# Four chained cross-attention layers: slot 0's steps reordered, loads moved to SyncE's queue, another end of the program

### What does this kernel compute?

```python
# layer 0
q = heads(hidden_states @ W_q); k_t = heads(text_ehs @ W_k); v_t = heads(text_ehs @ W_v)
scores_t = jnp.einsum('bhsd,bhtd->bhst', q, k_t) * attn_scale
probs_t = jax.nn.softmax(scores_t, axis=-1)
text_out = jnp.einsum('bhst,bhtd->bhsd', probs_t, v_t)
attn_scores = jnp.einsum('bhsd,bhnd->bhsn', q, k_ip) * attn_scale
qsem = jnp.einsum('bhst,bte->bhse', probs_t, text_ehs)
sem = jnp.einsum('bhse,bne->bhsn', _l2norm(qsem), _l2norm(ip_ehs))
probs_ip = jax.nn.softmax(attn_scores + SEM_SCALE * sem, axis=-1)
probs_ip = probs_ip * spatial_mask[None, None, :, None]
out = (text_out + IP_SCALE * ip_out) @ W_out + b_out + residual
...
# layer 1: text and image keys, each with its own softmax; the image scores
# get a term from a softmax over all columns; masked by spatial_mask
# layer 2: out_text = _attend(q, k, v, sm_scale); out_ip = _attend(q, k_ip, v_ip, sm_scale)
# layer 3: four segments of keys (77, 4, 4 and 171), each with its own softmax
out = _merge(h_txt) + SCALE_OBJ * _merge(h_obj) + SCALE_OTH * _merge(h_oth) + SCALE_IP * _merge(h_ip)
out = (out @ to_out_w + to_out_b + residual) / RESCALE
```

### What was edited?

In slot 0 ACT's exponentials by row come at the head of a step, the turned rows and their copies come behind the text product and the squares, each of batch 0's remaining units of scores gets a step of its own, and batch 1's units go to the end of the steps. The fixed banks are 3 for the former and 2 for the latter. VIP and VW move from slot 0 to slot 1. Of the loads that ACT issued, those of batch 1 now stand behind the first hop's square root and the others are issued by SyncE (SP). At the end, the last hops may also use banks 2 and 3, the last quad of heads uses bank 7, DVE makes the last sums over segments in place of POOL, and PE multiplies zeros at two places of slot 16.

```diff
 NPARTS = 3
 COPIES = {"K": [slice(0, 3), slice(3, 5), slice(5, 6)], "Q": [slice(1, 6, 2), slice(0, 5, 4), slice(2, 3)]}
-CONSTANTS = 6
+CONSTANTS, LATE_CONSTANTS = 2, 4
...
@@ -105,37 +105,45 @@
 DIRECT = 2
-def quad_units(a, j, order=(0, 1, 2, 3)):
-    return [(a, j, u) for u in order]
+def quad_units(a, j):
+    return [(a, j, u) for u in range(4)]
 def first_units():
     own = [quad_units(0, j) for j in range(QUADS)]
-    second = [unit for j in range(QUADS) for unit in quad_units(1, j, (1, 0, 3, 2))]
+    second = [unit for j in range(QUADS) for unit in quad_units(1, j)]
     third = [unit for j in range(QUADS) for unit in quad_units(2, j)]
     fourth = [unit for j in range(3) for unit in quad_units(3, j)]
     table = {-1: {h: [] for h in range(H)}, 0: {h: [] for h in range(H)}, 1: {h: [] for h in range(H)}}
+    late = {h: [] for h in range(H)}
     for j in range(DIRECT):
         table[-1][4 + 4 * j] = own[j][:2]
         table[-1][5 + 4 * j] = own[j][2:]
-    for j in range(DIRECT, QUADS):
-        for step, units in enumerate((own[j][:1], own[j][1:2], own[j][2:])):
-            table[0][4 * j - 4 + step] = units
-    for h, count in ((8, 1), (9, 1), (11, 2), (12, 1), (13, 1), (15, 2), (16, 2), (17, 2), (18, 2), (19, 2)):
-        table[0][h] = table[0][h] + [second.pop(0) for _ in range(count)]
+    for h in range(4, 16):
+        table[0][h] = [own[h // 4 + 1][h % 4]]
+    for h in range(8, 20):
+        if h >= 16:
+            table[0][h] = [second.pop(0)]
+        late[h] = [second.pop(0)]
     for h in range(2):
         table[1][h] = [second.pop(0) for _ in range(2)]
     for h in range(2, 12):
         table[1][h] = [third.pop(0) for _ in range(2)]
     for h in (12, 13, 14, 16, 17, 18):
         table[1][h] = [fourth.pop(0) for _ in range(2)]
-    return table
-
-
-FIRST_UNITS = first_units()
+    return table, late
+
+
+FIRST_UNITS, LATE_UNITS = first_units()
 LATER_QUADS = {}
+
+
+def late_units(s, h):
+
+
+    return LATE_UNITS[h] if s == 0 else []
 def score_units(s, h):
@@ -201,9 +209,9 @@
 PLACES = {
     "filling": dict(K=[1], Q=[3], NORM=[0], V=[7]),
-    "first": dict(K=[1, 6, 15], Q=[3, 9, 18], VIP=[8, 11], VW=[10, 14], V=[12], M=[17]),
+    "first": dict(K=[1, 6, 14], Q=[3, 9, 18], V=[12], M=[17]),
     "second": dict(FULL=[0], PT=[4], K=[2], LATE=[3, 5], SEM=[6], SEMT=[8], V=[11], M=[4, 14], AT=[9], WT=[15], OUT=[17],
-                   EARLY=[16, 19], Q=[19]),
+                   EARLY=[16, 19], Q=[19], VIP=[6, 10], VW=[8, 13]),
     "text": dict(FULL=[0], PT=[4], K=[2], LATE=[3, 5], SEM=[6], SEMT=[8], V=[11], M=[13], AT=[9], WT=[15], OUT=[17],
                  EARLY=[16, 19], Q=[19]),
     "after text": dict(FULL=[0], PT=[4], K=[1], LATE=[2, 3], SEM=[6], SEMT=[7], V=[11], M=[14], AT=[9], WT=[14], OUT=[16],
...
         keys["V"] = [("V", 0, 0)]
-    if s == 0:
+    if s == 1:
         keys["VW"] = [("VW", 0), ("VW", 1)]
         keys["VIP"] = [("VIP", 0), ("VIP", 1)]
...
+
+
...
+    _, s, rnd, _ = key
+    return s == SLOTS - 1 and rnd == len(t_rounds(layer(s))) - 1
+
+
...
 def hop_banks(s):
-    return [5] if 0 <= s < B else [5, 6]
+    return [5] if 0 <= s < B else [5, 6, 2, 3] if s == SLOTS else [5, 6]
...
-                for i, unit in enumerate(score_units(s, h)):
+                for unit in score_units(s, h) + late_units(s, h):
                     banks = score_banks(s)
-                    bank = banks[(n if s else h + i) % len(banks)]
+                    bank = banks[n % len(banks)] if s else 2 if unit in late_units(s, h) else 3
                     self.unit[unit] = (n, bank, last.get(bank))
                     self.first_unit.setdefault(unit[0], unit)
...
@@ -558,6 +577,10 @@
         pool_step = sem("pool_step")
         block = ctx.enter_context(nc.Block())
+        def values_bank(s, j):
+
+            return bank[7 if (s, j) == (SLOTS - 1, QUADS - 1) else 4]
+
         def heads_of(unit):
...
             heads = len(t_rounds(layer(s))[rnd]) * P // HROWS[layer(s)]
+            if last_round(key):
+                return steered[:, qt, 0:heads * g * D].rearrange("p (h g d) -> p h g d", h=heads, g=g)
             return scaled[:, qt, 0:heads * g].rearrange("p (h g) d -> p h g d", g=g)
         def last_values_hop(s):
...
                                  made.rearrange("(r h s) q -> h r s q", h=2, s=2 * (j1 - j0))[half])\
                         .then_inc(m_loaded[batch(m)], 16)
+            load(headmask[:], "headmask", loaded_mask)
+            load(segmask[:], "segmask", loaded_const)
+            load(wv_keys[:], "wv_keys", loaded_w[0])
+            load(ident[:], "ident", loaded_const)
             sp.wait_ge(text_zeroed, 1)
             load_text(0)
+            load(identb[:], "identb", loaded_late)
+            load(spatial[:], "spatial", loaded_late)
             first_to_stack()
+            for b in range(2, B):
+                load_ctx(sp, b)
+                load_x(sp, b)
+            load(bo[:], "bo", loaded_late)
+            load(ipmask[:], "ipmask", loaded_late)
+            load(wvip[:], "wvip", loaded_w[0])
             load(wo[:], "wo", loaded_wo)
             keys_to_stack(1)
             queries_to_stack(1)
@@ -761,6 +798,9 @@
                 n, b, before = plan.hop[key]
                 if before:
                     pe.wait_ge(hop_taken[b], before)
+                elif b in (2, 3):
+
+                    pe.wait_ge(s_free, len(plan.unit))
                 if key == plan.first_on_6_after_text:
...
             def score_pair(s, h, exp, units):
-                if exp and s == 0:
-                    rows_turned(h)
-                    exp = False
                 if exp:
                     for i in range(2):
...
                 pe.wait_ge(probs_ready, max(plan.exps[s * H + h] for h in quad_heads(j)))
                 n = quads_done(s) + j
-                if n and part == 0:
+                out = values_bank(s, j)
+                if part == 0 and out is bank[7]:
+
+                    pe.wait_ge(s_free, len(plan.unit))
+                elif n and part == 0:
                     pe.wait_ge(outT_ready, n)
                 if n == 0 and part == 0:
...
                         r = 64 * (i % 2) + 32 * part * shifted
-                        ins = mm(bank[4][r:r + wide, shifted * S:(shifted + 1) * S], columns[:, k:k + wide],
+                        ins = mm(out[r:r + wide, shifted * S:(shifted + 1) * S], columns[:, k:k + wide],
...
                     pe.wait_ge(attn_ready, s + 1)
+                    if s == SLOTS - 1:
+                        pe.wait_ge(summed, plan.sums[("T", s, len(t_rounds(l)) - 2, QT - 1)])
                     out = begin(key)
...
             pe.wait_ge(warm_zeroed, 1)
             warm(2)
+            def keep_streaming(count):
+
+                scores_left(pe, SLOTS * H - 2)
+                for _ in range(count):
+                    mm(bank[0][:, 0:S], zeros[:, 0:P], zeros[:], start=True, stop=True)
+
             for s in range(FIRST, LAST + 1):
                 exp = 0 <= s < SLOTS
                 at = hops(s)
                 for h in range(H):
                     u = h % 4
                     units = score_units(s, h)
-                    if h % 2 == 0 or units:
-                        score_pair(s, h, exp and h % 2 == 0, units)
+                    if units or (h % 2 == 0 and s):
+                        score_pair(s, h, exp and h % 2 == 0 and s > 0, units)
                     done = behind(s, h)
                     if done:
                         if u == values_step(s) and layer(done[0]) > 0:
@@ -1101,16 +1152,22 @@
                                 hop(key)
                             at[h] = at[h][-1:]
                             text_product(*done)
+                    if s == 0 and h % 2 == 0:
+                        rows_turned(h)
                     for key in at[h]:
                         if key[0] in LONG:
                             long_hop(key, 1)
                         else:
                             hop(key)
+                    if s == LAST and h in STREAM:
+                        keep_streaming(STREAM[h])
                     if (s, h) == (FIRST, 0):
                         warm(1)
                     for key in at[h + 1] if h + 1 < H else []:
                         if key[0] in LONG:
                             long_hop(key, 0)
+                    if late_units(s, h):
+                        score_pair(s, h, False, late_units(s, h))
                 if s == SLOTS - 1:
                     for part in range(2):
                         values_product(s, QUADS - 1, part)
@@ -1123,15 +1180,6 @@
             act.dma_start(ip_keys[:], t["image_keys"]).then_inc(loaded_ip, 16)
             act.dma_start(wq[:, 0], t["wq"][:, 0]).then_inc(loaded_wq[0], 16)
             load_x(act, 0)
-            act.dma_start(headmask[:], t["headmask"]).then_inc(loaded_mask, 16)
-            for name, dst in (("segmask", segmask), ("ident", ident), ("identb", identb),
```

(62 more changed lines are left out.)

### What did one profiled run look like?

The page is one execution under the profiler, slowest core; times in us unless marked ns, Lnnn a source line. Parts: engine busy times, 40 slices in busy tenths (PEclk is TensorE's granted clock), DMA queues, the critical chain, the costliest instruction groups (busy, mean ns, idle before and its releaser), DMA issues.

```text
span 647.9 us, 12389 instructions
## 1 busy us (share of the span) xinstructions
PE 560.3 (86%) x4122; PEld 368.8 (57%) x4122; DVE 392.2 (61%) x1583; ACT 398.8 (62%) x1003; POOL 153.7 (24%) x260
## 2 busy tenths in 40 slices
PE   5898789999999999995777878888899899888884
PEld 3476566666777777774434445455565565554542
DVE  1533346766455355424866898987876878778121
ACT  1576455665578567654755777876756766656661
POOL 4111201200110011003335476751411201112021
PEclk8599899999999999997777899899998999999997
DMA  8846213440072032001304132514524424210100
GB/s 191 170 111 189 64 29 84 103 118 10 24 186 65 7 76 52 8 16 41 71 14 109 15 94 53 111 39 96 134 56 84 109 64 114 69 34 2 26 12 10
DMA packets 61259, 46.29 MB, mean 71 GB/s; under 512 B 4482, under 2 KB 59722, under 8 KB 61198
## 3 DMA queue, kind: packets, MB, share of 16 engines
q1 hardware_dynamic: 58286, 43.44, 28.5%
q10 hardware_dynamic: 2912, 2.07, 1.6%
HBM read 27.95 MB, written 17.55 MB: 70 GB/s over the span
## 4 chain that ended last, share of the span: by engine, by line
PE 58%; DVE 21%; ACT 11%; issue 5%; POOL 2%; ACTq 2%; DMA 1%; SPq 0%; DVEq 0%; POOLq 0%
PE bank L917 19%; DVE negmax L1431 8%; PE bank L925 8%; PE bank L831 5%; PE bank L886 4%; PE bank L946 4%; PE bank L981 4%; ACT probs L1162 4%; PE bank L799 3%; DVE bank L1458 2%; PE bank L893 2%; DVE bank L1446 2%; PE bank L793 2%; DVE rest L1572 2%; PE bank L1015 1%
## 5 line engine op out<-in xcount | busy, mean ns | idle before, releaser
L1431 DVE TENSOR_REDUCE negmax<-bank 128x2 f32<-128x154 f32 (+3 forms) x600 | 187.4, 365 | 18.9 <-PE bank L799 18.1
L1162 ACT ACTIVATE probs<-bank 128x512 f32<-128x512 f32 x260 | 142.9, 595 | 44.9 <-PE bank L831 26.6
L917 PE MATMUL bank<-early_late,probs 128*128 128x269 f32 x640 | 166.3, 403 | 3.0 <-DVE parts_out L1469 2.8
L917 PEld LDWEIGHTS bank<-early_late,probs 128*128 128x128 f32 x640 | 116.7, 191 | 36.2 <-issue 10.3
L1209 ACT ACTIVATE bank<-bank 128x256 f32<-128x256 f32 x160 | 59.3, 371 | 75.2 <-PE bank L917 74.3
L831 PE MATMUL bank<-qstack,kstack 54*128 54x256 bf16 (+1 forms) x600 | 60.1, 277 | 33.2 <-ACT probs L1162 13.8
L799 PE MATMUL bank<-kstack,qstack 48*128 48x256 bf16 x624 | 62.7, 275 | 6.3 <-ACT shared L1175 5.1
L831 PEld LDWEIGHTS bank<-qstack,kstack 54*128 54x128 bf16 (+1 forms) x600 | 18.9, 94 | 81.9 <-ACT probs L1162 45.7
L1738 POOL TENSOR_TENSOR early_late<-vals_wide,colscale 128x26 f32<-128x26 f32 x80 | 17.2, 237 | 202.9 <-PE bank L917 195.3
L1760 POOL TENSOR_TENSOR shared<-shared 128x512 f32<-128x512 f32 x40 | 51.4, 1286 | 56.7 <-ACT shared L1138 56.7
L1469 DVE COPY parts_out<-bank 128x13 f32<-128x13 f32 x160 | 25.4, 168 | 61.2 <-ACT bank L1209 60.4
(11 more groups left out here) (127 smaller groups left out, 769.4 us busy)
## 6 DMA issues: line engine op xcount, KB each, us to landing
kstack<-k_dram SPq DMA_DIRECT2D x32, 240.0 KB
qstack<-q_dram SPq DMA_DIRECT2D x32, 240.0 KB, 4.5
k_dram<-ksplit SPq DMA_DIRECT2D x16, 240.0 KB, 3.7
q_dram<-qsplit SPq DMA_DIRECT2D x16, 240.0 KB, 2.3
k_dram<-ksplit SPq DMA_DIRECT2D x16, 160.0 KB, 2.7
q_dram<-qsplit SPq DMA_DIRECT2D x16, 160.0 KB, 2.0
early_late<-in_text SPq DMA_DIRECT2D x4, 512.0 KB
early_late<-in_text SPq DMA_DIRECT2D x4, 496.0 KB
```

What stands on the lines that cost most here:

```text
L917: ins = mm(out[:, 0:E + COLS], probs[:, n % 8, c, qt * P:(qt + 1) * P], text[:, batch(s) % 2, n % RING, c, 0:E + COLS], start=(c == 0), st ...
L1162: nc.scalar.activation(dst, source, ACT.Exp, scale=SCALE).then_inc(probs_ready, 1)
L1431: return nc.vector.tensor_reduce(dst[:, :, g:z], src[:, :, lo:hi].rearrange("p s (g k) -> p s g k", g=z - g), AX.X, ALU.max, negate=True)
```

### What were the times without the change?

| what | value |
|---|---|
| time, median of 3 | 652.53 us (650.8 to 656.21) |
| profiled execution, its time and its span | 649.95 us, span 647.9 us |
| PE busy | 560.3 us, 86% of the span |
| ACT busy | 398.8 us, 62% |
| DVE busy | 392.2 us, 61% |
| POOL busy | 153.7 us, 24% |
| chain that ended last | PE 58%, DVE 21%, ACT 11%, issue 5% |

### Faster or slower?

Faster: a run takes 3.1% less time than it did.

| | before | after |
|---|---|---|
| median, these runs | 651.83 us (650.8 to 656.21) | 632.38 us (629.23 to 634.83) |
| ratio, after to before | | 0.9686, 95% interval 0.9623 to 0.975 |
| profiled span | 647.9 us | 629.7 us |
| PE busy | 560.3 us (86%) | 559.7 us (89%) |
| ACT busy | 398.8 us | 398.3 us |

The kernel is 3.1% faster. PE and ACT are busy for nearly the same time; what went is mostly idle time of PE. The first lines are the timeline of the changed kernel's start, which answer to the earlier trace rows (L1274 is the square root that was L1226, L833 the direct products that were L793).

What follows compares the result with a forecast made beforehand. PE's order of work was taken to carry the time, busy 86% of the span, idle waiting for ACT and POOL. The sum: 652.5 - 5.5 - 2.5 - 5 + 1 - 3.5 = 637 us, range 630 to 644.

Steps and rivals of the forecast that it cites:

- Start, 5.5 us for ACT's earlier square root: At the start, fewer loads ahead of ACT's first square root let PE begin about 5.5 us earlier.
- Start, 2.5 us from a shorter slow stretch behind a shorter idle stretch: At the start, a shorter PE idle stretch should shrink the slow first eight direct products, worth about 2.5 us.
- Slot 0, 5 us from the exponentials less 1 us given back: In slot 0, exponentials ahead of ACT's copies remove most of some 8 us of waits, 5 us net; slot 1 returns 1.
- VIP and VW only change slots: Slots 0 and 1: moving VIP and VW was claimed only to shift their work between slots; no separate gain given.
- slot 1 gives back 1 us: In slot 1, already dense, the move of VIP and VW was expected to cost 1 us.
- End, 3.5 us: At the end, DVE's sums, zeros keeping PE running (last projection near 2 us) and idle banks together give 3.5 us.
- AT's wait of 2.12 us for POOL's sums shrinks because DVE makes the last ones: At the end, DVE's two sums cost part of what POOL's links cost, cutting AT's 2.12 us wait; no separate size.
- The way to the other side: SP's longer queue delays batches 0 and 1's stacks, DVE absorbs slot 0's gain, other waits take the end's: 653 us.

Runs made afterwards that it cites:

- a fifth: The changed kernel with two more products of zeros in the start's gap between the first queries' projection and the direct scores; 631.49 us, a single execution.
- the two runs that reached slot 0 over 6 us earlier: The changed kernel with POOL's last sums and old end banks, zeros kept (630.3 us); the changed kernel with two more products of zeros in the start's gap (631.49 us).

### Why was the prediction right, and which of its steps were wrong?

The forecast was 637 us (630 to 644); the changed kernel takes 632.38 us against 651.83 us of the kernel before, ratio 0.9686 (0.9623 to 0.975). The direction and the range held. Two terms of the sum were mis-sized, and their errors partly cancel, which is luck: slot 0 was expected to give 4 us net and gave 9.1 us, a shorter slow stretch in the start was expected to give 2.5 us and gave 0.35 us. The time came out 4.6 us below the forecast.

**The main cause** is slot 0's order: with slot 0 alone put back as it was (its order, and VIP and VW in it), the kernel took 642.86 us, 10.5 us of the 19.5 us gained. By the traces, PE's stretch from the first turned rows of slot 0 to layer 1's first product went from 139.66 to 130.54 us, and 8.6 us of those 9.1 us are idle time of PE that is gone. Its waits for ACT's exponentials by row fell from 5.1 to 0.3 us and stayed at 0.3 us when VIP and VW alone were put back, so slot 0's order removed them. ACT now takes the exponentials at the head of a step, ahead of its copies and squares, and each unit of scores has a step to itself; which of these did it was not tested apart.

**Start, 5.5 us for ACT's earlier square root: about right.** ACT issued loads until 12.92 us and now takes its first square root at 2.38 us; PE's direct scores start at 13.85 in place of 18.66 us, 4.8 us earlier. With the loads alone put back on ACT's queue the kernel took 636.84 us, and both marks behind the start came 4.2 us later, so nothing behind it absorbed the gain. Some of the size is chance. With the root early, DVE's first masked product waits 2.48 us for PE's projections, and when those end depends on the warming products: the two behind the key norms took 1.96 us in the changed kernel's trace and 1.1 us in those with the old slot 0 and without the zeros at the end, where the direct scores started at 12.86 and 12.82 us. (There were eighteen loads ahead of the root, not seventeen, as the prediction had it.) The bytes moved are the same (46.29 and 46.31 MB); what changed is whose time the issuing takes. The Trainium skill, in "DMA: Bandwidth & Descriptors", section "Issuing engines are not separate DMA queues", says that initiating DMAs on several engines at once saves only the sequencer's time to initiate them, which is usually small relative to the DMA itself. The trace agrees on what was saved; one issue is short, 0.4 to 1.5 us, but eighteen in a row held ACT's square root for 12.2 us, and PE waited for the chain behind it.

**Start, 2.5 us from a shorter slow stretch behind a shorter idle stretch: wrong.** From the first direct product to the first turned rows it took 13.59 us before and 13.24 us after, so this term measured 0.35 us. With the loads put back on ACT, and 6.56 us idle ahead of the products in place of 2.15 us, it took 12.99 us, even less. The eight first products still took 6.78 us (7.20 before): from 14.4 us on, the granted clock was 0.50, the low level (1.2 GHz). An idle stretch of 2.15 us was followed by that level in four runs; in a fifth, with the same idle stretch and on another chip than at least three of those, the clock was granted in full and they took 3.70 us. The length of the idle stretch did not set the length of the slow one.

**Slot 0, 5 us from the exponentials less 1 us given back: too small, 9.1 us measured.** The cause was named right, the size not. The prediction counted some 8 us of waits for exponentials, of which 5 us would go net; the trace before has 5.1 us of them, and 4.8 us went. Putting slot 0's order back costs 7.3 us, mainly those 4.8 us, a wait for the stack of queries (1.6 us, none in the changed kernel) and 1.1 us more of busy time, such as eight products behind a wait that take 3.95 us in place of 2.1 to 2.2 us. The step that failed outright is that VIP and VW only change slots and that slot 1 gives back 1 us. With those two alone put back in slot 0 the stretch took 134.42 in place of 130.54 us and PE idled 7.9 in place of 4.5 us: the move gained 3.9 us. In slot 0 PE stood still for DVE's masked products and ACT's copy of `vw` (1.9 us in three waits); at their steps in slot 1 one wait of 0.6 us is left. Up to the start of slot 1 (its first product of `qstack` and `kstack`) PE needed 7.5 us less, and from there to layer 1's first product 3.6 us more, though the products of VIP and VW that moved there take 5.0 us. So slot 1, dense as it is, gave nothing back beyond the work itself: PE idled less there too, as a wait of 1.1 us for DVE's copies went. The whole-kernel times (634.3 us, ratio to the kernel before 0.9698, 0.9619 to 0.9778) are too wide to show that. One trace carries it, in a stretch that took 130.52 to 130.54 us in three traces with the same slots 0 and 1 (two more, which entered it over 6 us earlier and idled 1.9 us and more ahead of products of the stacks, took 132.68 and 134.07 us).

**End, 3.5 us: the size right, 3.8 us measured, one step not.** Without the zeros the last eight products took 3.70 us in place of 1.95 us and the end 1.74 us longer; with POOL's sums and the old banks but with the zeros, the end took 2.1 us longer. The two make up the 3.8 us. The step that did not come is that AT's wait of 2.12 us for POOL's sums shrinks because DVE makes the last ones: without the zeros PE still waited 2.08 us there for POOL's sum of the round before, which ended 0.17 us behind DVE's in both traces. What went is the gap of 0.81 us between the two last groups of values products and the gap of 0.82 us inside the transposes T, with AT 3.62 us behind the start of T in place of 4.76 us.

**The way to the other side** (a longer queue of SP delays the stacks, DVE takes slot 0's gain in slot 1) did not happen: in the changed kernel PE has no wait for a stack, its waits for DVE's maxima in the stretch are 1.9 us against 1.3 us before, and the lead of 14.3 us at layer 1's first product is 14.4 us at the last values products. That the lead stays to 0.1 us is luck: in the eight traces here the way between these two marks, the same code in all, took 457.8 to 463.1 us. And stacks are not far off: in the two runs that reached slot 0 over 6 us earlier, PE idled 2.0 and 1.9 us ahead of products of the stacks of batches 0 and 1.

### What carries over to other kernels?

Place marks on the bottleneck engine in both traces and subtract: a lead that appears in one stretch and stays tells where a change works, to tenths of a microsecond where the granted clock is the same, when whole times scatter by several. Where one engine both issues loads and computes, its first computation stands behind all its issues (12.2 us here); loads that nobody needs yet go behind its first link in the chain or to an idle queue. When a wait has two conditions, look up when each was met; the row names one. Within a step, an engine should first do what the bottleneck engine waits for; and a hop whose operand makes a round trip through two engines belongs where its answer has time, even in a slot that looks full.

### What did the runs show of the hardware?

Zeros on an idle PE kept its clock: 18 products of 128x256 in bf16, 2.3 us in all in the time of waits, went with a granted clock of 1.00 under the last eight products (1.95 us) in place of 0.50 (3.70 us), and delayed AT by nothing (3.62 us behind the start of T with them, 3.60 us without).

The clock behind a short gap is not the same in every run: 2.15 us of idle time gave eight products in 6.7 to 7.2 us four times and in 3.70 us once, the once on another chip than at least three of the four. So a single trace can't judge a change that aims at the clock, and traces of two chips should not be mixed for it.

From 300 to 420 us, mostly layer 1, PE is less busy (80% in the changed kernel, 89% over the whole), and the granted clock there differed from run to run with nothing changed: 0.77 to 0.91 in eight traces. The windows view, the changed kernel:

```profile
300.00:420.00 120.00, 95.57 (x851) 55.57 (x850) 98.75 (x377) 85.48 (x180) 65.41 (x71) 0.90 0.25 59
```

And the run without the zeros at the end:

```profile
300.00:420.00 120.00, 101.42 (x815) 56.36 (x812) 93.97 (x362) 80.38 (x167) 62.13 (x68) 0.79 0.24 55
```

At a clock of 0.79 in place of 0.90 the way from the first FULL product to the last transposes T took 465.8 us (156.27 to 622.09) in place of 461.5 us (157.63 to 619.13). That is the scatter of about 4 us in which whole times hide effects of the size of the smaller parts here.
